# Attention with edge labels: value rows computed together in the key wait, first logits ahead of the constants, second batch's constants in the fourth turn

### Which function is being tuned?

```python
self_feat = concat([v, q_exp]) @ W_self.T + b_self        # 2 x 2048 x 512
output = self_feat
for d in range(2):
    A = (adj if d == 0 else swapaxes(adj, 1, 2))[:, :, :20, :]   # 11 labels
    cond, vb = A.sum(-1), A @ w_bias + b_bias
    kv = self_feat[:, :20]
    qh, kh = heads(self_feat @ Wq[d].T + bq[d]), heads(kv @ Wk[d].T + bk[d])
    aff = einsum('bnhd,bmhd->bnhm', qh, kh) / sqrt(32)
    aff = where(cond > 0, aff, NEG) + vb
    w = softmax(aff)
    output += einsum('bnhf,hgf->bnhg', einsum('bnhm,bmf->bnhf', w, kv), Wout[d]) + bout[d]
return v + relu(output)
```

### What was edited?

The value rows of both directions are computed in one block after the key rows, ahead of the folds: direction 0 into partitions 0 to 39 and direction 1 into partitions 64 to 103 of one PSUM bank. The output weights and the first edge labels are loaded ahead of the query weights. Half of the first tile's logits stands between folds and constants, and more of them behind the constants. The constants of batch 1 are made in the turn of index 3, after the self features. The constants' stationary tiles have 8 columns instead of 104. The first two tiles have their softmax one by one instead of together. Edge sums of DVE and small sums of `crow` (now on POOL) are placed otherwise.

```diff
+        gc_rows = rep_f[0:QW, :].rearrange("p (e n) -> p e n", e=2)
...
-        foldP = [lgP[:, 1, :], lgP[:, 0, :], trP[:, 1, :], trP[:, 0, :]]
-        valP = [lgP[:, 1, :], trP[:, 0, :]]
+        foldP = [lgP[:, 0, :], trP[:, 0, :], trP[:, 1, :], lgP[:, 1, :]]
...
+            sp.dma_start(adj_sb[:, :, :, :], adj[0]).then_inc(adj_in, 16)
+            for d in range(ND):
+                sp.dma_start(wo_raw[:, d, :, :], woT[d].rearrange("(c p) n -> p c n", p=P)).then_inc(wo_in[d], 16)
             for c in CHUNKS:
                 for d in range(ND):
                     sp.dma_start(wq_raw[:, d, c, :], wq[d, c * P:(c + 1) * P, :]).then_inc(wq_in[c], 16)
-            sp.dma_start(adj_sb[:, :, :, :], adj[0]).then_inc(adj_in, 16)
...
+            sp.wait_ge(v_ready, 1)
             for d in range(ND):
-                sp.dma_start(wo_raw[:, d, :, :], woT[d].rearrange("(c p) n -> p c n", p=P)).then_inc(wo_in[d], 16)
+                for r in range(2):
+                    for b in range(B):
+                        sp.dma_start(vt[r * WB + d * NG:r * WB + (d + 1) * NG, b, :],
+                                     rows_a[d * VR + b * NG:d * VR + (b + 1) * NG, 0,
+                                            r * NBLK * DH:(r + 1) * NBLK * DH])\
+                            .then_inc(vt_in, 16)
...
+            def first_logits(h, first, end):
+
+                for c in range(first, end):
+                    if h == 0 and c % 2 == 0:
+                        pe.wait_ge(sl_ready, c // 2 + 1)
+                    for a, m in ((sh, t_hi), (sh, t_lo), (sl, t_hi)):
+                        mm(lgP[:, h, 0:HALFK], a[:, c, 0:P], m[:, 0, c, h * HALFK:(h + 1) * HALFK],
+                           c == 0 and a is sh and m is t_hi, False)
...
-            def value_rows(d):
-
-                pe.wait_ge(wo_in[d], 16)
+            def value_rows():
+
                 for c in range(KC):
-                    last = mm(valP[d][0:N20, :], s20T[:, c, :], wo_raw[:, d, c, :], c == 0, c == KC - 1)
+                    for d in range(ND):
+                        if c == 0:
+                            pe.wait_ge(wo_in[d], 16)
+                        last = mm(lgP[d * VR:d * VR + N20, 1, :], s20T[:, c, :], wo_raw[:, d, c, :], c == 0, c == KC - 1)
                 last.then_inc(v_done, 1)
...
+            pe.wait_ge(krow_ready, ND)
+            value_rows()
...
-            value_rows(0)
+            first_logits(0, 0, KC)
             pe.wait_ge(fold_hi, NFOLD)
             pe.wait_ge(fold_lo, NFOLD)
             pe.wait_ge(cst2_step, 2)
             pe.wait_ge(bq_ready, 1)
             consts(0, 0)
             consts(0, 1)
-            pe.wait_ge(v_ready, 1)
-
-            for g in range(NSG):
+            first_logits(1, 0, KC // 2)
+            pe.wait_ge(gc_ready, 2)
+            turn_edges(0)
+            first_logits(1, KC // 2, KC)
+            edges(0)
+            logits(1, 0, KC)
+            edges(1)
+
+            for g in range(1, NSG):
                 logits(2 * g, 0, KC - 1)
-                if g == 0:
-                    pe.wait_ge(gc_ready, 2)
-                    turn_edges(0)
                 if g == 1:
-                    pe.wait_ge(gc_ready, 2 * B)
                     turn_edges(1)
                 logits(2 * g, KC - 1, KC)
                 edges(2 * g)
-                if g == 0:
-                    consts(1, 0)
-                if g == 1:
-                    pe.wait_ge(v_ready, ND)
-                if g >= 1:
-                    turned(2 * g - 2, 0)
-                    turned(2 * g - 2, 1)
+                turned(2 * g - 2, 0)
+                turned(2 * g - 2, 1)
                 if g == NSG - 1:
-                    continue
+                    break
                 logits(2 * g + 1, 0, 1)
-                if g >= 1:
-                    turned(2 * g - 1, 0)
+                turned(2 * g - 1, 0)
                 logits(2 * g + 1, 1, 2)
-                if g >= 1:
-                    turned(2 * g - 1, 1)
+                turned(2 * g - 1, 1)
                 logits(2 * g + 1, 2, 3)
-                if g >= 1:
-                    values(g - 1)
+                values(g - 1)
                 logits(2 * g + 1, 3, KC)
                 edges(2 * g + 1)
-                if 1 <= g < NSG - 1:
-                    for r in range(2):
-                        self_high(g + 1, r)
-                        self_low(g + 1, r)
-                if g == 0:
-                    pe.wait_ge(vbT_ready, 1)
+                for r in range(2):
+                    self_high(g + 1, r)
+                    self_low(g + 1, r)
+                if g == CONSTS_TURN:
+                    consts(1, 0)
                     consts(1, 1)
-                    pe.wait_ge(gc_ready, 2 * B - 1)
-                    value_rows(1)
-                elif g + 1 < NSG:
-                    turn_edges(g + 1)
+                    pe.wait_ge(gc_ready, 2 * B)
+                turn_edges(g + 1)
...
+            act.wait_ge(crow_done, 1)
+            nc.scalar.activation(crow[:, :], trP[0:B + 1, 1, :], ACT.Copy).then_inc(crow_ready, 1)
+            act.wait_ge(k_done, 1)
+            act.wait_ge(v_done, 1)
+            nc.scalar.activation(rows_a[0:VR + N20, 0, :], lgP[0:VR + N20, 1, :], ACT.Copy).then_inc(v_ready, 1)
...
+            edges_out(0)
+            row_sums(1)
+            exponentials(1, 0, 1)
+            self_hi(1, 0)
+            self_hi(1, 1)
+            exponentials(2, 1, 2)
+            edges_out(1)
...
+                if g == CONSTS_TURN:
                     consts_hi(1, 0)
-                if 1 <= g < NSG - 1:
-                    split_hi(g + 1)
-                if g + 1 < NSG:
-                    row_sums(g + 1)
-                if g >= 1:
-                    weights_out(2 * g - 2)
-                    if g == NSG - 1:
-                        last_exponentials()
-                    weights_out(2 * g - 1)
-                if g + 1 < NSG:
-                    self_hi(g + 1, 0)
-                    if g == 0:
-                        self_hi(1, 1)
-                        consts_hi(1, 1)
-                    exponentials(g)
-                else:
-                    half_exponentials(0)
-                    half_exponentials(1)
-                if g == 0:
-                    values_out(1)
-                elif g + 1 < NSG:
-                    self_hi(g + 1, 1)
-                if g + 1 < NSG:
-                    edges_out(g + 1)
+                    consts_hi(1, 1)
...
+            edge_bias(0, 0, 6)
...
+            edge_bias(0, 6, L)
+            dve.wait_ge(vbn_set, 2)
+            edge_rows(0)
...
+            first_keys(0)
             consts_lo(0, 1)
-            dve.wait_ge(w_set, 2)
-
-            for g in range(NSG):
+            edge_bias(1, 0, 5)
+            mask(0)
+            shift(1, 0, 1, 1)
+            edge_bias(1, 5, 8)
+            zero_flags(0)
+            total(1, 0, 1)
+            weigh(1, 0, 1)
+            mask(1)
+            self_lo(1, 0)
+            self_lo(1, 1)
+            shift(2, 1, 2, 2)
+            row_flags(1)
+            edge_bias(1, 8, L)
+            total(2, 1, 2)
+            weigh(2, 1, 2)
...
+                total(g + 2, 0, 2)
+                self_lo(g + 1, 1)
+                if g == CONSTS_TURN:
+                    consts_lo(1, 0)
                     consts_lo(1, 1)
-                total(g + 1, 0, 2)
```

More of the change, by code:

```diff
@@ L40 @@
 VK = CR + 2 * CN
+QW = 2 * CN
+VR = 64
 NEG = -9000000000000000.0
@@ L139, in build @@
         cst = sb("cst", [P, KC, B, 2])
-        cst2 = sb("cst2", [P, KC, B, VK], F32R)
-        bq_st = sb("bq_st", [P, ND * KC, VK])
+        cst2 = sb("cst2", [P, KC, B, QW], F32R)
+        bq_st = sb("bq_st", [P, ND * KC, QW])
         bk_s = sb("bk_s", [P, ND * KC])
@@ L145, in build @@
         rep_f = sb("rep_f", [P, HK])
+        gc_rows = rep_f[0:QW, :].rearrange("p (e n) -> p e n", e=2)
         keys_sb = sb("keys_sb", [P, ND * KC, B, NG])
         base0 = sb("base0", [P, 2, TPG, ND])
-        rows_a = sb("rows_a", [2 * NV, ND, F])
+        rows_a = sb("rows_a", [P, ND, F])
         crow = sb("crow", [B + 1, F])
@@ L201, in build @@
         WARM = 2
+        NFB = len(foldP)
+        CONSTS_TURN = 3
         CHUNKS = (0, 2, 1, 3)
@@ L227, in _ @@
                     sp.dma_start(wq_raw[:, d, c, :], wq[d, c * P:(c + 1) * P, :]).then_inc(wq_in[c], 16)
-            sp.dma_start(adj_sb[:, :, :, :], adj[0]).then_inc(adj_in, 16)
-            sp.dma_start(xn_sb[0], xn[0]).then_inc(xn_in[0], 16)
             sp.wait_ge(bout_zeroed, 1)
             sp.dma_start(bout_sb[1:2, :, :], bout).then_inc(bout_in, 16)
+            sp.dma_start(xn_sb[0], xn[0]).then_inc(xn_in[0], 16)
+            sp.wait_ge(v_ready, 1)
             for d in range(ND):
-                sp.dma_start(wo_raw[:, d, :, :], woT[d].rearrange("(c p) n -> p c n", p=P)).then_inc(wo_in[d], 16)
+                for r in range(2):
[4 more added lines that the diff above has]
+                            .then_inc(vt_in, 16)
```

(202 more changed lines are left out.)

### Where does the old version spend its time?

How to read it: one execution, slowest core, us unless ns; L and a number is a source line. 1 busy time by engine, 2 the same in 40 slices (tenths; PEclk the granted TensorE clock), 3 DMA queues, 4 the chain that set the end, 5 groups by cost and what they waited for, 6 DMA issues and landing times.

```text
span 313.8 us, 6549 instructions
## 1 busy us (share of the span) xinstructions
PE 302.7 (96%) x2616; PEld 277.3 (88%) x2616; DVE 256.2 (82%) x472; ACT 139.6 (44%) x253; POOL 78.5 (25%) x74
## 2 busy tenths in 40 slices
PE   7997999999999999999999999999999999999983
PEld 4976969778999999999999999999999999999971
DVE  7886697797969896989698978988798878884995
ACT  5760551462626262635344353626262617171342
POOL 3039200053034402431161205330443035303000
PEclk9999799999999999999999999999999999999998
DMA  7999035021613170508050615062503541301003
GB/s 242 396 396 365 2 136 183 14 77 66 252 65 138 57 264 24 179 1 316 2 204 1 248 72 201 2 233 85 199 5 110 207 145 59 125 13 67 2 1 134
DMA packets 15696, 41.46 MB, mean 132 GB/s; under 512 B 1937, under 2 KB 2225, under 8 KB 15666
## 3 DMA queue, kind: packets, MB, share of 16 engines
q1 hardware_dynamic: 15666, 41.05, 36.2%
HBM read 32.48 MB, written 8.39 MB: 130 GB/s over the span
## 4 chain that ended last, share of the span: by engine, by line
PE 86%; DVE 5%; DMA 2%; SPq 2%; issue 2%; ACT 1%; DVEq 0%; ACTq 0%
PE lgP L285 41%; PE sP L285 32%; PE trP L378 8%; PE trP L285 4%; DMA area_c<-in_wkT 2%; PE trP L367 1%; DVE keyblk L992 1%; DVE den L875 1%; ACT xh L576 1%; DVE area_a L785 1%; SPq L220 1%; SPq L216 1%; DVE mx L858 0%; SPq L224 0%; ACT rs_junk L584 0%
## 5 line engine op out<-in xcount | busy, mean ns | idle before, releaser
L285 PE MATMUL lgP<-t_hi,sh 128*128 128x304 f32 x256 | 67.5, 333 | 0.3 <-DVE sl L779 0.3
L285 PE MATMUL sP<-xh,w_hi 128*128 128x256 f32 x256 | 61.6, 284 | 0.3 <-ACT xh L576 0.2
L285 PE MATMUL sP<-xh,w_lo 128*128 128x256 f32 x256 | 61.4, 283 | 0.0
L285 PE MATMUL lgP<-t_lo,sh 128*128 128x304 f32 x256 | 59.7, 302 | 0.0
L285 PE MATMUL lgP<-t_hi,sl 128*128 128x304 f32 x256 | 59.5, 302 | 0.0
L591 ACT ACTIVATE sh<-sP 128x512 fp32r<-128x512 f32 x32 | 18.9, 597 | 85.7 <-PE sP L285 83.8
L599 ACT ACTIVATE area_c<-trP 106x512 f32<-106x512 f32 x64 | 36.4, 596 | 39.8 <-PE trP L378 39.8
L285 PEld LDWEIGHTS sP<-xh,w_hi 128*128 128x128 f32 x256 | 48.3, 191 | 1.3 <-ACT xh L576 0.7
L285 PEld LDWEIGHTS sP<-xh,w_lo 128*128 128x128 f32 x256 | 48.4, 191 | 0.2
L285 PEld LDWEIGHTS lgP<-t_hi,sh 128*128 128x128 f32 x256 | 40.8, 189 | 7.8 <-issue 6.6
L285 PEld LDWEIGHTS lgP<-t_lo,sh 128*128 128x128 f32 x256 | 43.0, 188 | 0.0
(11 more groups left out here) (141 smaller groups left out, 450.3 us busy)
## 6 DMA issues: line engine op xcount, KB each, us to landing
out<-area_c SPq DMA_DIRECT2D x32, 256.0 KB, 2.5
adj_sb<-in_adj SPq DMA_DIRECT2D x8, 880.0 KB, 6.1
xT<-in_xT SPq DMA_DIRECT2D x10, 512.0 KB, 4.5
xn<-in_xn SPq DMA_DIRECT2D x8, 512.0 KB, 6.9
area_b<-in_xn SPq DMA_DIRECT2D x8, 512.0 KB, 5.0
area_b<-in_xT SPq DMA_DIRECT2D x5, 512.0 KB, 4.2
area_c<-in_wkT SPq DMA_DIRECT2D x8, 256.0 KB, 6.8
area_b<-in_wq SPq DMA_DIRECT2D x8, 256.0 KB, 8.2
```

What stands on the lines that cost most here:

```text
L285: return nc.tensor.matmul(o, a, b, start=start, stop=stop, skip_group_check=True)
```

### What were the times without the change?

| what | value |
|---|---|
| time, median of 3 (lowest, highest) | 314.52 us (314.49, 316.18) |
| the profiled execution's own time / span | 315.55 us / 313.8 us |
| PE, DVE, ACT, POOL busy | 302.7, 256.2, 139.6, 78.5 us |
| granted clock of TensorE, whole span | 0.991 |
| granted clock from 32 to 40 us | 0.80 |
| PE busy from 72 to 290 us | all of it |
| PE, value rows of direction 0 / of direction 1: start, duration | 41.60 us, 3.63 us / 60.29 us, 3.63 us |
| DVE, one edge sum of `edge_bias` (L728), mean | 413 ns |
| PE busy from 20 to 32 us / from 64 to 72 us | 9.95 of 12 us / 7.27 of 8 us |

### What was expected?

TensorE was taken to have no idle time in steady turns, with VectorE becoming the bound in the opening. 6.2 us gained minus 5.0 us in the fourth turn gave 1.2 us net: 313.3 us, range 310.8 to 315.6.

### Did it help?

New time over old: 1.0093, so slower.

The changed kernel takes 317.81 us (median of 4; 316.96 to 318.55) against 314.5 us for the kernel before (4 runs): ratio 1.0093, interval 1.0048 to 1.0139; by the medians it is 3.3 us slower. Measured again, with 7 runs against 27 of the kernel before, it took 318.09 us against 315.71 us: ratio 1.0084, interval 1.0058 to 1.0109, 2.4 us slower by the medians. The profiled execution took 317.35 us, span 315.4 us, 1.6 us more than the span of before.

The account below looks back on a forecast made before the run.

Parts of the forecast that it names:

- Value rows side by side, started in the key wait: Opening, TensorE: both value-row blocks, 3.63 us each, overlap in different array columns, taking about 3.6 us together from 29.5 us.
- Full speed for the folds, 1.8 us back: Opening, TensorE: without the 2.02 us idle time, the first two fold rows (2.19, 2.03 us) run at full speed, saving 1.8 us.
- A new wait of nearly 4 us before the third tile: Opening: TensorE's first two tiles end near 53.3 us, but VectorE lets the third start at 57.2 us, nearly 4 us wait.
- Constants at 5.0 us in the fourth turn: Fourth turn, saturated TensorE: 3.8 us of constants come back, with a 1.3 us wait for ScalarE copy and VectorE step: 5.0 us.
- a lead of 6.2 us that reaches the fourth turn: Third tile's turn: TensorE's work comes about 6 us earlier; 6.2 us enters the net sum, against 5.0 us in the fourth turn.
- The way to the other side: Opening and fourth turn: new 4 us wait slows the clock, costing 1.9 us; constants' wait a microsecond longer: 316.2 us.

### Why was the prediction wrong?

The forecast was 313.3 us, 1.2 us faster; measured were 317.81 us, 3.3 us slower, outside the range of 310.8 to 315.6.

**The main cause of the slowdown is the move of the second batch's constants out of the opening into the fourth turn.** With the constants alone put back behind the second tile's labels, the changed kernel took 313.91 instead of 318.09 us, ratio 0.9946 to the kernel before instead of 1.0084. The same move made alone in the kernel before cost it 3.5 us (319.17 against 315.71 us). Without the constants at all the changed kernel took 312.58 us, so they cost 5.5 us in the fourth turn and only 1.3 us in the first. In the opening TensorE has to wait for VectorE anyway, and 3.7 us of its matmuls fit there; in the fourth turn TensorE has no idle time, and they bring a wait of 1.06 us along. Step by step:

- **Value rows side by side, started in the key wait (right).** I took 3.6 us for both directions, from the overlap of narrow blocks in the attention values; they took 3.63 us (16 records, 30.28 us on). The Trainium skill (TensorEngine Tiling (Array Packing), The Solution and Theoretical Speedup) gives up to a factor of 2 where a matmul's small dimension is at most 64; here that is the 40 columns of the stationary side, and the trace agrees.
- **Full speed for the folds, 1.8 us back (right in the traces, its worth in the median not shown).** The first fold rows had taken 2.19 and 2.03 us after 2.02 us of idle time; with no idle time there they take 1.20 us, at a granted clock of 1.00 from 32 to 40 us instead of 0.80. But the 1.8 us were read from an execution of 315.55 us and taken off a median of 314.52 us, and the clocks on record, below, suggest that most executions behind that median had no such fall.
- **A new wait of nearly 4 us before the third tile (place right, size high).** 2.93 us there, and 1.34 us one tile earlier that I hadn't counted: the change puts five edge sums of the next turn ahead of the first tile's mask, so that this mask started at 51.10 us though the tile had closed at 50.28. I took TensorE's second tile to end near 53.3 us and it ended at 55.5, 0.9 us of that from a later start of the self features; the third tile started at 58.44 us, not 57.2. VectorE there:

```profile
49.12 2.07 DVE L731 SCALAR_TENSOR_TENSOR vb<-adj_sb,x20c_sb,vb 128x160 f32<-128x160 int32 x4
51.10 0.85 DVE L788 TENSOR_TENSOR area_a<-lgP,cap 128x304 f32<-128x304 f32 x2
```

- **Constants at 5.0 us in the fourth turn (right in the trace; my terms, 3.8 and 1.3, add to 5.1).** 4.77 us between the tiles on either side, 5.5 us by the runs with and without them.
- **The step that failed: a lead of 6.2 us that reaches the fourth turn.** The lead was 5.96 us at tile 2, but 3.43 us when the constants came, less than the 4.77 us that they took there. I read the opening's VectorE chain to the third mask and took every later turn for one that TensorE bounds, although the change moves the cap of the second group behind the maximum and the edge rows behind the first outputs. In the kernel before they stood ahead of these outputs:

```profile
71.73 0.24 DVE L735 CAST vbn<-vb 128x160 fp32r<-128x160 f32 x1
...
74.58 1.29 DVE L894 SCALAR_TENSOR_TENSOR area_c<-sP,xT 128x512 f32<-128x512 f32 x2 [1.30 <-PE sP L285]
```

VectorE's timeline in the changed kernel shows what the move did in turn 1:

```profile
63.90 0.85 DVE L788 TENSOR_TENSOR area_a<-lgP,cap 128x304 f32<-128x304 f32 x2
69.22 1.29 DVE L897 SCALAR_TENSOR_TENSOR area_c<-sP,xT 128x512 f32<-128x512 f32 x2 [4.46 <-PE sP L289]
70.43 1.34 DVE L738 CAST vbn<-vb 128x160 fp32r<-128x160 f32 x1
71.80 0.33 DVE L740 TENSOR_TENSOR vbn<-vb,vbn 128x160 fp32r<-128x160 f32 x1
...
75.93 0.24 DVE L746 TENSOR_SCALAR negvb<-vb 128x160 f32<-128x160 f32 x1
...
76.87 0.17 DVE L775 TENSOR_SCALAR vbn<-rowsum 128x8 f32<-128x8 f32 x1
```

VectorE stands idle for 4.46 us, and does this work right after, when it holds up the softmax, the flags and the remainders that TensorE then waits for. With the edge work put ahead of the outputs, into that idle time, the kernel took 315.96 us, 2.1 us less, and the lost 1.90 us between tiles 3 and 4 was back (9.67 us apart, not 11.56).

- **The way to the other side (named, half of it right).** I gave 316.2 us for a clock that falls in the new wait and a longer wait for the constants. In one of two profiles of the changed kernel the clock did fall to 0.50 in a wait of 2.90 us, and tile 2 closed 2.5 us later than in the other; its span was 1.5 us longer (316.9 against 315.4 us). The wait for the constants was shorter than I took, 1.06 us against 1.3. The Trainium skill (TensorE: Matmul & The Clock Gate, What's actually happening) has the gate pass half the clock after idle time, 1.2 GHz, and the moment of a change vary between runs of one kernel; the 0.50 and the two unlike profiles agree.

Summed by the trace of the first profile: 3.43 us ahead at tile 7, 4.77 us of constants, so 1.34 us behind at tile 8, and no turn after that changes it by more than 0.1 us; the spans differ by 1.6 us. The medians differ by more, 2.4 and 3.3 us, and the clocks on record point to why. Of 27 executions of the kernel before, 10 had a mean granted clock of 0.996 or more, 313.81 to 315.37 us and a median span of 312.4 us; the other 17 had 0.993 or less, 315.15 to 317.84 us and 314.1 us. The profiled execution of the kernel before (0.991, span 313.8 us) is one of the second kind: its clock fell in the key wait. The first profile of the changed kernel (0.996, span 315.4 us) has no such fall in its opening, and against the first kind it is 3.0 us behind. Three of the four times behind the median of 314.5 us (314.23, 314.49 and 314.52 us) are below all of the second kind. So a good part of the 1.8 us that I took back for the folds was probably not in the median that I took them from. No profile of the kernel before without the fall was kept, so this isn't shown, and how much of it there is stays open.

### What carries over to other kernels?

Before work is moved out of a stage, ask which engine bounds that stage and which bounds the one that receives it: 3.7 us of matmuls cost 1.3 us beside a wait for VectorE, and 5.5 us in a turn in which TensorE was always busy. A lead that was won early has to be followed through every turn up to the point where it is spent, on every engine whose order the diff touches; here a third of it was lost in one turn by two small blocks placed behind a VectorE idle time of 4.5 us instead of in it. A wait that takes the place of another brings its clock risk along. And what is read from one profile is to be compared with executions of the same granted clock: the profiled execution of the kernel before was 1 us longer than the median from which the forecast was counted.

### What did the hardware show beside that?

**Copies and scalings of VectorE that wait for GpSimd.** The cast of `vb` to `vbn` takes 0.24 us in the kernel before and in the other turns read here, but 1.34 us in turn 1 of the changed kernel, and ended just after GpSimd's subtraction did. In the same turn of the kernel with the second batch's constants back in the opening it took 1.34 us too. VectorE's rows and then GpSimd's, changed kernel:

```profile
24.29 2.67 DVE L971 COPY bq_st<-x20c_sb 128x16 f32<-128x16 f32 x1
...
43.34 0.70 DVE L746 TENSOR_SCALAR negvb<-vb 128x160 f32<-128x160 f32 x1
```

```profile
25.12 1.81 POOL L1138 MEMSET area_a<- 128x2048 f32 x1
...
41.32 2.62 POOL L1150 TENSOR_TENSOR crow<-crow,bout_sb 3x512 f32<-3x512 f32 x2
...
69.27 2.40 POOL L1101 TENSOR_TENSOR xl<-area_b,xh 128x1024 fp32r<-128x1024 f32 x1 [19.11 <-PE sP L289]
```

The three long ones end at 26.96, 44.04 and 71.77 us, GpSimd's at 26.93, 43.94 and 71.67 us: each VectorE instruction ends within 0.1 us of the end of GpSimd's. The Trainium skill (SBUF — State Buffer, SBUF: two separate sides) calls the port pair that GpSimd shares with VectorE's two-port modes an exclusive lock, held for the whole instruction; these ends agree. In turn 1 the cast is 1.1 us longer than usual, which would be 1.1 of the 1.9 us lost. With the edge work placed ahead of the outputs the cast ran while GpSimd was idle and took 0.23 us.

**The clock after idle time isn't the same in each execution.** After an idle time of 2.93 us the granted clock stayed at 1.00 in one profile of the changed kernel; in the other it fell in an idle time of 2.90 us and was 0.50 from 57.5 to 64 us. With the edge work ahead of the outputs it fell too, some 0.7 us after the same wait (2.91 us). Shorter waits went both ways: the clock fell after 1.68 us in the kernel with the constants in the first turn (0.50 from 52 to 55 us) and after 1.55 us in the kernel without the second batch's constants (0.50 from 51.5 to 54 us), and stayed at 1.00 after 1.34, 1.42, 1.46 and 1.70 us in other profiles. What a fall costs depends on what comes behind it: in the kernel without the constants TensorE's next wait for VectorE was 1.57 us instead of 2.93, and tile 2 closed at 61.93 us, not later than the 62.13 us of the changed kernel's profile without a fall.
